# Expert stage moved ahead of attention, with mixed block sizes and the top-k rounds issued behind the experts

**Profiler page.** How to read it: one execution, slowest core, us unless ns; L and a number is a source line. 1 busy time by engine, 2 the same in 40 slices (tenths; PEclk the granted TensorE clock), 3 DMA queues, 4 the chain that set the end, 5 groups by cost and what they waited for, 6 DMA issues and landing times.

```text
span 3588.5 us, 60779 instructions
## 1 busy us (share of the span) xinstructions
PE 3203.1 (89%) x19240; PEld 2839.4 (79%) x19240; DVE 2195.9 (61%) x4120; ACT 1718.0 (48%) x3254; POOL 1390.6 (39%) x1130
## 2 busy tenths in 40 slices
PE   5796367769999998999999889999999999999993
PEld 5585346658888877788888779999999999999993
DVE  4698988878888883465555324545454545454544
ACT  3453223335555552355555425555555555555552
POOL 3452233323434342333333324344434444444445
PEclk8898678879999999999999999999999999999997
DMA  6201020021111115200000255555556565555556
GB/s 222 89 18 44 9 87 13 12 95 45 51 39 59 42 53 198 77 24 33 24 28 24 78 211 197 199 198 197 204 191 206 193 207 192 204 195 207 191 200 226
DMA packets 122081, 429.22 MB, mean 120 GB/s; under 512 B 13088, under 2 KB 20256, under 8 KB 119840
## 3 DMA queue, kind: packets, MB, share of 16 engines
q1 hardware_dynamic: 102000, 374.43, 30.2%
q0 software_dynamic: 6848, 29.36, 2.2%
q10 hardware_dynamic: 13168, 24.65, 1.9%
HBM read 353.95 MB, written 74.45 MB: 119 GB/s over the span
## 4 chain that ended last, share of the span: by engine, by line
PE 72%; DVE 11%; issue 9%; ACT 3%; POOL 2%; DMA 1%; DVEq 1%; SPq 0%; POOLq 0%; ACTq 0%
PE banks L440 24%; PE banks L441 23%; PE banks L442 23%; DVE m L986 2%; PE banks L1670 2%; DVE acc L994 2%; DVE PT_lo L1224 1%; DVE probs L1207 1%; ACT banks L697 1%; DVE acc L1125 1%; PE banks L1738 1%; POOL ow_lo L1488 1%; POOL g_a L1512 0%; DMA we<-in_we 0%; POOL g_b L1512 0%
## 5 line engine op out<-in xcount | busy, mean ns | idle before, releaser
L1504 POOL TENSOR_TENSOR wdn_lo<-we,wdn_hi 128x512 fp32r<-128x512 f32 x322 | 571.6, 1775 | 837.8 <-ACT wdn_hi L858 837.8
L440 PE MATMUL banks<-xeT_hi,wgu_hi 128*128 (+1 forms) x2576 | 730.1, 283 | 1.5 <-DVE xeT_lo L1298 1.5
L442 PE MATMUL banks<-xeT_hi,wgu_lo 128*128 (+1 forms) x2576 | 729.7, 283 | 0.0
L441 PE MATMUL banks<-xeT_lo,wgu_hi 128*128 (+1 forms) x2576 | 729.6, 283 | 0.0
L1442 POOL TENSOR_SCALAR probs<-probs,rinv 128x128 f32<-128x128 f32 (+6 forms) x224 | 349.5, 1568 | 688.7 <-DVE rinv L1213 688.7
L440 PEld LDWEIGHTS banks<-xeT_hi,wgu_hi 128*128 128x128 f32 x2576 | 494.1, 192 | 14.9 <-issue 1.9
L1015 DVE TENSOR_TENSOR wgu_lo<-we,wgu_hi 128x1024 fp32r<-128x1024 f32 x324 | 397.2, 1226 | 175.9 <-ACT wgu_hi L848 167.9
L441 PEld LDWEIGHTS banks<-xeT_lo,wgu_hi 128*128 128x128 f32 x2576 | 494.2, 192 | 11.6
L442 PEld LDWEIGHTS banks<-xeT_hi,wgu_lo 128*128 128x128 f32 x2576 | 494.1, 192 | 0.0
L1306 DVE TENSOR_TENSOR hf<-banks,sg 128x256 f32<-128x256 f32 x322 | 136.8, 425 | 373.8 <-ACT sg L840 373.8
L848 ACT ACTIVATE wgu_hi<-we 128x1024 fp32r<-128x1024 f32 x322 | 335.5, 1042 | 0.0
(11 more groups left out here) (250 smaller groups left out, 7784.7 us busy)
## 6 DMA issues: line engine op xcount, KB each, us to landing
we<-in_we SPq DMA_DIRECT2D x324, 768.0 KB, 4.2
oT_d<-oT SPq DMA_DIRECT2D x64, 256.0 KB, 2.1
oT_raw<-oT_d SPq DMA_DIRECT2D x32, 512.0 KB, 3.4
xs_d<-zero SPq DMA_DIRECT2D x23, 512.0 KB, 5.5
xe<-xs_d SPq DMA_DIRECT2D x23, 512.0 KB, 5.6
ys_d<-ye ACTq DMA_DIRECT2D x23, 512.0 KB, 4.8
wh_raw<-in_wh SPq DMA_DIRECT2D x32, 320.0 KB, 2.9
ow_raw<-in_ow SPq DMA_DIRECT2D x32, 256.0 KB, 3.5
```

The costliest lines, as they stand in the source:

```text
L440: pe.matmul(out, left[0], right[0], start=start, stop=False, skip_group_check=True)
L441: pe.matmul(out, left[0], right[1], start=False, stop=False, skip_group_check=True)
L442: return pe.matmul(out, left[1], right[0], start=False, stop=stop, skip_group_check=True)
L1504: pool.tensor_tensor(wdn[1][:, 1 - q, :], we[:, (m + 1) % NWR, 2 * D:], plain(wdn[0][:, 1 - q, :]), ALU.subtract).then_inc(wdnlo_ok.sem, w ...
```

**Timings so far.**

| what | us |
|---|---|
| time, median of 3 runs (lowest, highest) | 3591.78 (3589.85, 3592.47) |
| the profiled execution, its own time | 3590.4 |
| its span | 3588.5 |
| TensorE matmul busy | 3203.1 (89%) |
| VectorE busy | 2195.9 (61%) |
| ScalarE busy | 1718.0 (48%) |
| GpSimd busy | 1390.6 (39%) |

**Task.**

```python
xn = layernorm(x)
# attention, for each of the 2 batches of 1024 tokens, 16 heads
iq = rope(qr @ idx_wq_b_w.T);  ik = rope(layernorm(xn @ idx_wk_w.T))
idx_scores = einsum('bqh,bhqk->bqk', iw, relu(einsum('bqhd,bkd->bhqk', iq, ik)))   # causal
_, top_idx = top_k(idx_scores, 128)                     # keep = those keys, and causal
attn = softmax(where(allowed, einsum('bqhd,bkhd->bhqk', qh, kh) * SCALE, NEG))
a = einsum('bhqk,bkhd->bqhd', attn, v).reshape(b, s, 2048) @ o_w.T
# experts: 2048 tokens x 2 = 4096 rows, sorted by expert
w, idx = top_k(softmax(xn @ gate_w), 2);  w = w / sum(w)
h = silu(ragged_dot(rows, w1, sizes)) * ragged_dot(rows, w3, sizes)   # 512 -> 1792
f = ragged_dot(h, w2, sizes)                                          # 1792 -> 512
out = x + a + (w[0] * f[first] + w[1] * f[second])
```

**Change tried.** The expert stage now follows the two index stages, and attention comes last. The 4096 rows are laid out in 39 units of 128 rows instead of 46: 16 blocks of two units and 7 blocks of one unit, in the order 2, 2, 1. A block of one unit does half the columns in each `up` matmul and half the `down` matmuls; its weights are the same. `up` runs two chunks ahead of `down`. The top-k rounds leave the index and attention stages, and each of the 224 chunks of the blocks of two units carries one `find` and one `take` of the two batches. Rows are scattered to their experts in the index stage of batch 1, so all routing is done ahead of its loop. Expert rows are gathered and mixed into x in the output stages, and the mixing stage and the round trip of the attention part through HBM are gone. The diff, cut to its core:

```diff
 BLK = 256
-NBLK = (2 * T - NE) // BLK + NE
+UNITS = (2 * T - NE) // P + NE
+NPAIR = T // P
+NSINGLE = UNITS - 2 * NPAIR
+NBLK = NPAIR + NSINGLE
+GROUP = (2, 2, 1)
+GROUPS = NSINGLE
+TAIL = NPAIR - 2 * NSINGLE
...
 # VectorE: projection and index stages
-                    if b == 1:
-                        find_and_take(0, it * 2, FIRST_TILES)
...
-                    if b == 1:
-                        find_and_take(0, hp + ROUNDS // 2, LAST_TILES if u else FIRST_TILES)
...
                 if b == B - 1:
                     route_ranks()
+                    route_end()
...
 # VectorE: experts
+            def chunk(it, j, m, best, ahead):
+                product(it, j, m)
+                if best is not None:
+                    find(*best)
+                inner_lo(it, j, m)
+                if ahead is not None:
+                    up_lo(block_number(*ahead[0:2]) * KM + ahead[2], ahead[2] % NWR, m % 2)
+                if best is not None:
+                    take(*best)
...
+                    best = (n // (NT - 1), it * 2 + j, n % (NT - 1) + 1) if GROUP[j] == 2 else None
+                    chunk(*here, best, ahead)
...
 # ScalarE: experts
+            def chunks(it, j, last):
+                after = following(it, j)
+                for m in range(2, KM):
+                    gate(it, j, m)
+                    if m + 2 < KM:
+                        up_hi(it, j, m + 2)
+                    elif not last:
+                        up_hi(*after, m + 2 - KM)
+                    inner(it, j, m)
...
 # TensorE: experts
+            def up(it, j, m):
+                k, n = block_number(it, j), GROUP[j] * P
+                q, half = m % 2, k % 2 * KD
+                pe.wait_ge(wgulo_ok.sem, wgulo_ok.at(k * KM + m))
+                pe.wait_ge(h_ok.sem, h_ok.at(k * KM + m, 2))
...
+                for w in range(2):
+                    for c in range(KD):
+                        last = three(pe, banks[:, 2 + q, w * BLK:w * BLK + n], cut(wgu, slice(None), q, slice(w * D + c * P, w * D + c * P + P)),
+                                     cut(xeT, slice(None), at(half + c), slice(0, n)), c == 0, c == KD - 1)
+            def down_rows(it, j, m):
...
+                for a in range(GROUP[j]):
+                    last = three(pe, banks[:, 6 + a, :], cut(hT, slice(None), q, slice(a * P, a * P + P)), cut(wdn, slice(None), q), m == 0, m == KM - 1)
+            def products(it, j, last):
+                after = following(it, j)
+                for m in range(KM):
+                    if m + 2 < KM:
+                        up(it, j, m + 2)
+                    elif not last:
+                        up(*after, m + 2 - KM)
+                    down_rows(it, j, m)
+                    if m == NEXT_ROWS and not last:
+                        turn_rows(*after)
...
 # GpSimd: index stage of batch 1
+                        if b == B - 1:
+                            scatter((hp,), u)
...
 # VectorE: attention of batch 0
-                    best((find, 1), (find, 2), (take, 1))
...
 # GpSimd: output stages
+                    for k, g in enumerate((g_a, g_b)):
+                        pool.indirect_dma_start(g[:, t, :], None, ys_d,
+                                                            bass.IndirectOffsetOnAxis(ap=slots[:, k, n:n + 1], axis=0)).then_inc(g_in[t].sem, g_in[t].step)
 # VectorE: output stages
+                        dve.scalar_tensor_tensor(xo[:, t, :], g_a[:, t, :], gates[:, 0, b * NT + t:b * NT + t + 1], xo[:, t, :], ALU.mult, ALU.add).then_inc(mix_ok.sem, mix_ok.step)
+                        dve.scalar_tensor_tensor(xo[:, t, :], g_b[:, t, :], gates[:, 1, b * NT + t:b * NT + t + 1], xo[:, t, :], ALU.mult, ALU.add).then_inc(mix_ok.sem, mix_ok.step)
...
-            with dve.Fori(0, B * NT // NMIX) as it:
-                for j in range(NMIX):
-                    dve.wait_ge(part_in[j].sem, part_in[j].at(it))
-                    dve.wait_ge(g_in[j].sem, g_in[j].at(it * 2 + 1))
...
```

More of the change, by code:

```diff
@@ L95, in split_group, with block_number, first_tile, topk_at @@
     return b * PAIRS * each + NPR + hp * each + u * (NT0 + NPR + NT1)
+GROUP = (2, 2, 1)
+GROUP_TILES = sum(GROUP)
+GROUPS = NSINGLE
+TAIL = NPAIR - 2 * NSINGLE
+def block_number(it, j):
+    return it * len(GROUP) + j
+def first_tile(it, j):
+    return it * GROUP_TILES + sum(GROUP[:j])
+def topk_at(bt, k, i):
+    return (k * B + bt) * (NT - 1) + i - 1
+def following(it, j):
+    return (it, j + 1) if j + 1 < len(GROUP) else (it + 1, 0)
 class Ev:
@@ L162, in build @@
         iota8 = place("iota8", [P, NE])
-        lim8 = place("lim8", [P, NE])
-        iotab = place("iotab", [P, NBLK])
-        BATCH = cursor[0]
+        limits = place("limits", [P, UNITS_MAX])
+        iotab = place("iotab", [P, NPAIR])
+        ACCS = cursor[0]
+        wa_raw = place("wa_raw", [P, KD, NA])
+        cursor[0] = ACCS
+        scores_of = [place(f"acc{b}", [P, OFF[NT]]) for b in range(B)]
         qrT = pair("qrT", [P, KQ, S])
@@ L168, in build @@
         kpT = pair("kpT", [P, 2, S])
+        REST = cursor[0]
         ikT = pair("ikT", [P, S])
[L170 to L176, removed]
         REGION = cursor[0]
@@ L205, in build @@
         zero = place("zero", [P, 2, D])
-        wa_raw = place("wa_raw", [P, KD, NA])
+        PROJECTED = cursor[0]
+        wi_raw = place("wi_raw", [P, 2, KQ, P])
+        wi = pair("wi", [P, 2, KQ, P])
         WA = cursor[0]
         wa = pair("wa", [P, KD, NA])
-        wi_raw = place("wi_raw", [P, 2, KQ, P])
-        wi = pair("wi", [P, 2, KQ, P])
         cursor[0] = REGION
@@ L233, in build @@
         r_of = place("r_of", [P, NBLK])
-        assert cursor[0] <= WA
-        cursor[0] = REGION
+        rows = place("rows", [P, 2, D])
+        INDEXED = cursor[0]
+        assert INDEXED <= PROJECTED
+        cursor[0] = REST
+        wh_raw = place("wh_raw", [P, 640])
+        wp_raw = place("wp_raw", [P, KQ, P])
+        wh = pair("wh", [P, 640])
+        wp = pair("wp", [P, KQ, P])
+        HEADS = cursor[0]
         qn = pair("qn", [P, S])
@@ L251, in build @@
         oT = place("oT", [P, 2, 512])
-        rows = place("rows", [P, 2, D])
-        cursor[0] = REGION
+        cursor[0] = HEADS
         oT_raw = place("oT_raw", [P, 2, S])
@@ L405, in build @@
         hlo_ok = ev("hlo_ok", "dve", 2)
-        g_in = [dma_ev(f"g_in{j}", "pool") for j in range(NMIX)]
+        g_in = [dma_ev(f"g_in{j}", "pool") for j in range(NT)]
         xt_full = ev("xt_full", "pe", 2)
@@ L513, in _ @@
                     sp.dma_start(plain(there[b]), plain(part)).then_inc(kept_out.sem, kept_out.step)
+                if b == B - 1:
+                    for u in range(2):
+                        sp.dma_start(rows[:, u, :], xn_d[u]).then_inc(row_in[u].sem, row_in[u].step)
                 with sp.Fori(0, PAIRS - 1) as hp:
@@ L517, in _ @@
                         sp.dma_start(wi_raw[:, u], io["wi"][hp * 2 + u + 2]).then_inc(wi_in[u].sem, wi_in[u].step)
+                        if b == B - 1:
+                            sp.wait_ge(row_sc[u].sem, row_sc[u].at(hp * 2 + 1))
+                            sp.dma_start(rows[:, u, :], xn_d[hp * 2 + u + 2]).then_inc(row_in[u].sem, row_in[u].step)
                 sp.wait_ge(kept_out.sem, kept_out.at((b + 1) * len(kept) - 1))
                 if b == B - 1:
-                    first_weights()
-                barrier(sp, 2 * b + 1)
+                    sp.wait_ge(rt.sem, rt.at(RT_OWNED))
+                    expert = block_owner(0, 0)
+                    block_loads(0, 0, expert, range(NWR), False)
+                    for j in range(2):
+                        sp.wait_ge(row_sc[j].sem, row_sc[j].at(B * NT - 1))
+                    block_rows(0, 0)
+                barrier(sp, 2 * b + 1)
+            block_loads(0, 0, expert, range(NWR, KM), False)
+            for j in range(1, len(GROUP)):
+                block_loads(0, j, block_owner(0, j), range(KM), False)
+            with sp.Fori(1, GROUPS) as it:
+                for j in range(len(GROUP)):
+                    block_loads(it, j, block_owner(it, j), range(KM), False)
+            for j in range(TAIL):
+                block_loads(GROUPS, j, block_owner(GROUPS, j), range(KM), j == TAIL - 1)
+            barrier(sp, 4)
+            first_weights()
             for b in range(B):
@@ new lines, in inner, with block_out @@
+            def inner(it, j, m):
+                c, q, n = block_number(it, j) * KM + m, m % 2, GROUP[j] * P
+                act.wait_ge(down.sem, down.at(c, 2))
+                act.wait_ge(h_ok.sem, h_ok.at(c))
+                act.activation(hT[0][:, q, 0:n], hf[:, q, 0:n], ACT.Copy).then_inc(hhi_ok.sem, hhi_ok.step)
+                act.activation(wdn[0][:, q, :], we[:, m % NWR, 2 * D:], ACT.Copy).then_inc(wdnhi_ok.sem, wdnhi_ok.step)
+            def block_out(it, j):
+                k = block_number(it, j)
+                act.wait_ge(down.sem, down.at(k * KM + KM - 1))
```

(176 more changed lines are left out.)

399 lines of the change are left out of this document (152 added, 247 removed).

**After the run.** The kernel now needs 4.3% less time.

The changed kernel takes 3436.65 us (median of 4 runs, 3434.67 to 3442.76) against 3592.12 us: a ratio of 0.9567, with a 95% interval of 0.9556 to 0.9579. It is 155 us faster. The forecast was 3300 us, in a range of 3255 to 3370: the direction was right, and about half of the gain is missing.

A forecast was written before the change was run, and what follows sets the result against it. TensorE was taken to bound the experts, VectorE batch 1's projections and index. 3592 - 93 (experts) - 147 (top-k) - 15 (attention) - 51 (mixing) + 20 (filling) gave 3306, made 3300 us by batch 1's output stage; range 3255 to 3370.

The forecast's parts named there:

- Index stage of batch 1: Batch 1's projections and index fall from 454 us to batch 0's 282 plus about 25 for routing and scatters: 147 us saved.
- Experts: In the expert stage a small chunk takes about 3.4 us instead of 4.35; 98 of them save 93 us.
- VectorE under the experts: Top-k rounds add about 366 us to VectorE in the experts, 1064 of some 1310 us, and fit under TensorE.
- The rival: In the experts VectorE's `find`, `take` and cuts run in series with `up`: about 3666 us; chance of slower 0.04.
- Mixing: The mixing stage's 51.5 us go; the gathers should hide under TensorE in the output stages.
- Filling: New on the path: about 20 us to fill the experts and the first attention behind barriers.
- Attention: Attention of batch 0 comes near batch 1's 578 us, from 598: about 15 us saved.
- the terms for top-k and blocks: Savings of 147 us in batch 1's projections and index, and of 93 us from small chunks in the experts.

**Why the gain was half of the forecast.**

The kernel became 155 us faster since the mixing stage went (51.5 us), the top-k rounds left the index stage of batch 1 (55 us less there) and seven of the 23 expert blocks were halved (41 us less there). The forecast of 3300 us was a sum of five terms; the kernel took 3436.65 us. The main cause of the gap of 137 us is a wait in SyncE's program, ahead of the loads that it issues next: moving it gave back 82 us. The second is a jump in TensorE's program, 48 us. Smaller terms lie in the output stages and in the filling of stages.

**Index stage of batch 1: the step that failed most.** The forecast took the stage of batch 0 as the price of the stage of batch 1 once the top-k rounds were gone, plus 25 us for routing and scatters: 147 us saved. 55 us were saved, from 454 to 399. The rounds did leave VectorE, which went from 395 us of work to 236, but the stage did not follow, as the scatters brought a new wait: SyncE issues the load of a head's index weights, then waits for the scatter of a row tile, then loads the next rows. The scatter comes at the end of GpSimd's work on the head, and SyncE runs its program in order, so the next head's weights could not be asked for until it had landed. A head took 17.1 us, where it takes 10.9 in batch 0. With SyncE's wait for the scatters alone moved two heads later the kernel took 3355.12 us, 81.5 less, and two heads took 21.75 us. GpSimd's work was the same in both. The error was to price the scatter by its work and not to ask what stands behind its wait. The work itself was priced well: with the wait moved the stage takes 317 us against 282 in batch 0, and 10.4 of these 35 us are TensorE's wait for the first expert rows.

**Experts: the size was right within a block, and a term was left out.** A chunk of 128 rows was put at 3.4 us and takes 3.37, against 4.26 for 256 rows; matmuls of 128 columns start every 0.11 us and those of 256 every 0.12, so the smaller block saves little more than half of its `down` matmuls. By the formula of the section "LDWEIGHTS (loading the stationary operand)" of the Trainium skill's page "TensorE: Matmul & The Clock Gate", a weight load of 128 columns is estimated at 128/1.2 = 107 ns, whatever its rows. The trace agrees with its 0.11 us from one matmul of 128 columns to the next, each with a weight load of its own.

But the stage saved 41 us and not 93. Its loop body had grown from one block to three, and the forecast put the jump back at nothing. The loop runs seven times, so it jumps back six times. At each jump TensorE waited twice for no engine: 2.4 to 3.5 us at the jump, and 0.8 to 3.7 us some 5 to 6 us later. After the first wait of 3.21 us the granted clock was 0.50, the lower of the clock's two levels (1.2 GHz), and the matmuls of 256 columns started every 0.21 us before they went back to 0.12. With the seven groups written out, and nothing else changed, the stage took 1310 us at a granted clock of 1.00 and the kernel 3389.01: (1359 - 1310) / 6 = 8 us for each jump. 30.9 us of the 49 are waits in TensorE's records, and the rest fits the slow matmuls after them: at the first jump 24 `up` matmuls at 0.21 instead of 0.12 us and 6 `down` matmuls at 0.43 instead of 0.23 make an estimated 3 us.

The waits were not for data: one of the first pair lies between two of the 24 `up` matmuls of a chunk, where the kernel waits for nothing. An instruction queue carried a packet of 16 KB into each of the 12 waits, or at most 0.6 us ahead of it. It moved 95 packets in the stage, where it moved 7 under the loop of one block, with TensorE busy for 1395 of 1400 us. So it is most likely the instructions themselves that TensorE waited for. The section "Instruction fetch mechanics" of the Trainium skill's page "Runtime: NRT & Kernel Launch" says that a taken branch to a target outside of the instruction window must fetch it before it goes on, while sequential code is fetched ahead. The trace agrees: the same work in sequential code moved 77 such packets, and TensorE stood idle for only 3 us.

**VectorE under the experts: it fits, as forecast.** The rounds were put at 366 us and the stage at 1064 us of VectorE work. The instructions of the rounds took 380 us (182 for `find`, 198 for `take`), and VectorE was busy for 966 us. The small blocks explain 27 us of that difference (the work on the hidden rows went from 274 to 247 us); most of the rest is that neighbouring instructions overlap in the records: their lengths add up to 1043 us. TensorE waited 3.1 us for VectorE's weight parts in the whole stage. The rival, in which the rounds run in series with the matmuls and the time is 3666 us, did not come about.

**Mixing: the 51.5 us went, but not for nothing.** The forecast had the gathers hide under TensorE. The output stage of batch 0 grew from 96 to 111 us. VectorE waits there for the load of x (20.4 us) ahead of the first head's low part, and for gathered rows (7.2 us) ahead of the third's, while the 2 MB of x, the rows and the heads' own loads share the DMA engines. With the wait for x alone moved two heads later nothing changed (3434.54 us), as the wait for rows took its place at 22.8 us. With all mixing moved behind the low parts of heads 8 to 15 the kernel took 3426.93 us, 9.7 less. In batch 1 TensorE's wait for the first head grew from 6.7 to 12.9 us. The stretch grew by only 4 us, as in the kernel before it also held the 14.1 us in which TensorE waited for the experts to start.

**Filling: not a new cost.** The forecast added 20 us for TensorE's start in the experts and in the first attention. It waits there for 10.8 and 14.4 us, but in the kernel before it had waited for 14.1 and 17.6 us at the same two places.

**Attention: small and near.** Attention of batch 0 went from 598 to 587 us, 11 of the 15 us forecast.

**The whole.** With the scatters' wait moved and the groups written out the kernel took 3305.06 us, 5 us from the forecast. So the terms for top-k and blocks were sound, and the forecast missed the costs that the new arrangement itself brought: about 82 us for a wait ahead of loads in SyncE's program and 48 us for the jumps of a long loop. That only 5 us are left is in part luck: the 20 us for filling, which were no new cost, make up for the mixing, which was put at nothing and makes the two output stages 15 and 4 us longer. What was not separated: how much of the output stages' remaining stall each load causes, and how much of each jump is idle time and how much clock.

**What to carry to other kernels.**

When work with a DMA wait moves into a loop, look at the engine that issues the DMA: the loads that its program issues next wait too, so put the wait as late as the buffers allow. When a loop body grows to hold several blocks, look for a gap without a releaser at the jump back, for packets of an instruction queue in it, and for a lower clock behind it. When a stage of another batch is taken as the price of one, list what only the new one waits for, not only what it works on.

**What the runs showed of the hardware that was not expected.**

A jump back over three blocks cost 8 us a time here, in two waits and in slower matmuls, while the same instructions in one straight line left TensorE idle for 3 us in 1310, and a loop over one block for 5 us in 1400. After a gap of 3.21 us the granted clock was 0.50, and the matmuls of 256 columns started every 0.21 us instead of every 0.12.
